# Layer 1's keys in the slots stage, bf16 counts on TensorE, and slot look-ups inside the expert stage

## The edit

The first stage makes layer 0's keys and values only (its weights are loaded first, and the values of the four batches' last 26 keys take one product job, not four). The slots stage makes layer 1's, with ScalarE and GpSimd in VectorE's place, and brings the first expert's weights. The counts come from TensorE: a bf16 difference of the selection from tile to tile is multiplied with a triangle of ones. The table, now bf16, has two more columns, and the look-up uses one comparison in place of a one-hot. The 32 look-ups move into the expert stage: those of experts 0 to 2 run at its start, that of expert e + 3 during expert e.

```diff
+def store_keys(sp, scr, l, k, b, s):
+    stack = scr[f"kst{l}"][b].rearrange("p (g h n) -> p g h n", h=HG, n=KEYS)
+    for h in range(HG):
+        r = slice(DK * h, DK * (h + 1))
+        for at, rows_of in ((0, k["high"]), (DK, k["high"]), (2 * DK, k["low"])):
+            sp.dma_start(stack[at:at + DK, :, h, :], rows_of[r, b].bitcast(F32)).then_inc(s["stored"], 16)
+KV_JOBS = 13
+def kv_products(pe, ps, k, s, banks):
+    pe.wait_ge(s["wk_in"], 16)
+    pe.wait_ge(s["ctx_in"], 16 * B)
+    for j in range(KV_JOBS):
+        bank = j % banks
+        if j >= banks:
+            pe.wait_ge(s["evacuated"], j - banks + 1)
+        if j == 8:
+            pe.wait_ge(s["wv_in"], 32)
...
 def key_value_phase(nc, a, scr, c):
...
+            load_kv_inputs(nc, sp, a, 0, k, s)
...
+            for half in range(2):
+                sp.wait_ge(s["evacuated"], 4 * half + 4)
+                for b in (2 * half, 2 * half + 1):
+                    store_keys(sp, scr, 0, k, b, s)
             sp.wait_ge(s["dlow"], 1)
...
+            for b in range(B):
+                sp.wait_ge(s["evacuated"], 8 + b + 1)
+                store_values(sp, scr, 0, k, b, s)
+            sp.wait_ge(s["cleared"], 16 * 6 * B)
+            sp.wait_ge(s["evacuated"], KV_JOBS)
+            store_tails(sp, scr, 0, k, s)
...
 def expert_slots_phase(nc, a, scr, c):
...
+            load_kv_inputs(nc, sp, a, 1, k, s)
+            sp.dma_start(c["wgu_in"][:], a["gate_upT"][0:D, :].rearrange("(k p) f -> p k f", p=P)).then_inc(s["put"], 16)
+            sp.dma_start(c["wd_in"][:], a["downT"][0:F, :].rearrange("(k p) d -> p k d", p=P)).then_inc(s["put"], 16)
...
+            for half in range(2):
+                sp.wait_ge(s["evacuated"], 4 * half + 4)
+                for b in (2 * half, 2 * half + 1):
+                    store_keys(sp, scr, 1, k, b, s)
+            sp.wait_ge(s["weights"], 1)
...
+            for b in range(B):
+                sp.wait_ge(s["evacuated"], 8 + b + 1)
+                store_values(sp, scr, 1, k, b, s)
+            sp.wait_ge(s["evacuated"], KV_JOBS)
+            store_tails(sp, scr, 1, k, s)
...
         @block.scalar
         def _(act):
             act.wait_ge(s["shifted"], 1)
             act.activation(prob[:], prob[:], ACT.Exp).then_inc(s["exped"], 1)
             act.activation(edge[:], edge[:], ACT.Exp).then_inc(s["exped"], 1)
+            act.wait_ge(s["ctx_in"], 16 * B)
...
+            for j in range(8):
+                n, half = j % 4, j // 4
+                two = slice(2 * half, 2 * half + 2)
+                act.wait_ge(s["matmul"], j + 1)
+                reached(act, s["evacuated"], j - 1)
+                for b in (2 * half, 2 * half + 1):
+                    act.activation(k["kf"][:, j % 2, b % 2, :], ps[:, j % HB, (b % 2) * KEYS:(b % 2 + 1) * KEYS],
+                                   ACT.Identity, scale=k["tau"][:, b:b + 1], bias=bkt[:, n, b:b + 1]).then_inc(s["kf"], 1)
...
         @block.vector
...
-            dve.tensor_tensor(gt[:], gt[:], eq[:], ALU.add).then_inc(s["selected"], 1)
+            dve.tensor_tensor(sel[:], gt[:], eq[:], ALU.add).then_inc(s["selected"], 1)
             dve.wait_ge(s["selected"], 1)
-            link(dve.tensor_tensor(prob[:], prob[:], gt[:], ALU.mult))
+            dve.tensor_copy(step_up[:, 0, :], sel[:, 0, :]).then_inc(s["stepped"], 1)
+            dve.tensor_tensor(step_up[:, 1:NT, :], sel[:, 1:NT, :], sel[:, 0:NT - 1, :], ALU.subtract).then_inc(s["stepped"], 1)
+            link(dve.tensor_tensor(prob[:], prob[:], sel[:], ALU.mult))
...
-            dve.tensor_tensor_scan(count[:].rearrange("p e n -> p (e n)"),
-                                   restartT[:].rearrange("p e n -> p (e n)"),
-                                   selT[:].rearrange("p e n -> p (e n)"), 0.0, ALU.mult,
-                                   ALU.add).then_inc(s["counted"], 1)
...
-            with dve.Fori(1, E // 2 - 1) as j:
-                turn(j)
...
         @block.tensor
         def _(pe):
-            pe.wait_ge(s["selected"], 1)
+            kv_products(pe, ps, k, s, HB)
+            pe.wait_ge(s["made"], MADE)
+            pe.wait_ge(s["stepped"], 2)
             for e in range(E):
-                mm = pe.transpose(ps[0:NT, e // 4, (e % 4) * P:(e % 4 + 1) * P], gt[:, :, e], c["ident"][:])
+                if e == HB * 4:
+                    pe.wait_ge(s["evacuated"], KV_JOBS)
+                mm = pe.matmul(ps[0:NT, (HB + e // 4) % 8, (e % 4) * P:(e % 4 + 1) * P], step_up[:, :, e], tri[:],
+                               start=True, stop=True)
...
 def expert_phase(nc, a, scr, c):
...
+            def one_hot(m, q):
+                reached(dve, s["look_mm"], m - 1)
+                dve.tensor_scalar(ge[q][:], c["slots"][:], c["base"][:, bass.ds(m, 1)], None,
+                                  ALU.is_ge).then_inc(s["hot"], 1)
+            def ranks(m, bank):
+                dve.wait_ge(s["look_mm"], m + 1)
+                looked = ps[:, bank:bank + 2, 0:2 * LOOK].rearrange("p b (n w) -> p b n w", w=LOOK)
...
+                dve.tensor_tensor(le[:].rearrange("p (b n) w -> p b n w", b=2), looked[:, :, :, 0:P],
+                                  four(rel).unsqueeze(3).to_broadcast([P, 2, 2, P]), ALU.is_le).then_inc(s["le"], 1)
+                dve.wait_ge(s["le"], m + 1)
+                dve.tensor_reduce(rank[:], le[:], AX, ALU.add).then_inc(s["rank"], 1)
...
+                dve.tensor_copy(c["expert_rows"][:, bass.ds(CC * m, CC)], rank[:]).then_inc(s["ranked"], 1)
+            one_hot(0, 0)
+            one_hot(1, 1)
+            ranks(0, 4)
+            split_weights(0, 0, 0)
+            one_hot(2, 0)
+            ranks(1, 6)
+            split_weights(0, 0, 1)
+            ranks(2, 0)
+            split_weights(0, 0, 2)
...
                     if not last:
                         split_weights(e + 1, 1 - q, f)
+                    if ahead and f == 1:
+                        one_hot(e + 3, 1 - q)
                 if not last:
                     token_weights(e + 1, 1 - q)
+                if ahead:
+                    ranks(e + 3, 4)
...
+            def look_up(m, q, bank):
+                pe.wait_ge(s["hot"], m + 1)
+                for n in range(CC):
+                    at = (n % 2) * LOOK
+                    mm = pe.matmul(ps[:, bank + n // 2, at:at + LOOK], ge[q][:, n * P:(n + 1) * P],
+                                   c["table"][:, bass.ds(m, 1), :].rearrange("p o w -> p (o w)"), start=True, stop=True)
+                mm.then_inc(s["look_mm"], 1)
...
                     mm.then_inc(s["gu_mm"], 1)
+                    if not last and f == 1:
+                        pe.wait_ge(s["ranked"], min(e + 3, E) if isinstance(e, int) else e + 3)
                     if not last and f >= 1:
                         transposes(e + 1, 1 - q, (2 * f - 2, 2 * f - 1), False)
...
                 down(2, range(FC))
+                if ahead:
+                    pe.wait_ge(s["xT"], DC * (e + 2))
+                    look_up(e + 3, 1 - q, 4)
                 down(3, range(FC))
```

More of the change, by code:

```diff
@@ L99, in _, with reached, kv_tables, sb @@
                                base=0, pattern=[[-1, P]], channel_multiplier=1)
+def reached(engine, sem, value):
+    if not (isinstance(value, int) and value <= 0):
+        engine.wait_ge(sem, value)
+def kv_tables(nc, ctx, tag):
+    def sb(name, shape, dt=F32):
+        return ctx.enter_context(nc.sbuf_tensor(f"{tag}_{name}", shape, dt))
+    k = {}
+    k["ctxT"], k["tailT"] = sb("ctxT", [P, DC, B, KEYS]), sb("tailT", [P, DC, B * KTAIL])
+    k["wk"], k["wv"] = sb("wk", [P, DC, D]), sb("wv", [P, DC, D])
+    k["bk"], k["bv"] = sb("bk", [P, DC]), sb("bv", [P, D])
+    k["tau"] = sb("tau", [P, B])
+    k["kf"] = sb("kf", [P, 2, 2, KEYS])
+    k["high"], k["low"] = (sb(f"k_{part}", [P, B, GROUPS, KEYS], F32R) for part in ("high", "low"))
+    k["vm"], k["vt"] = sb("vm", [P, B, D]), sb("vt", [B * KTAIL, D])
+    return k
@@ new lines, in load_kv_inputs @@
+def load_kv_inputs(nc, sp, a, l, k, s):
+    sp.dma_start(k["wk"][:], a[f"WkT{l}"].rearrange("(k p) n -> p k n", p=P)).then_inc(s["wk_in"], 16)
+    for b in range(B):
+        sp.dma_start(k["ctxT"][:, :, b, :], a["ctxT"][b].rearrange("(k p) n -> p k n", p=P)).then_inc(s["ctx_in"], 16)
+    sp.dma_start(k["tau"][:], a["tau"].partition_broadcast(P)).then_inc(s["tau_in"], 16)
+    with nc.allow_non_contiguous_dma(reason="a bias by partition"):
+        sp.dma_start(k["bk"][:], a[f"bk{l}"].rearrange("(k p) -> p k", p=P)).then_inc(s["tau_in"], 16)
+    sp.dma_start(k["wv"][:], a[f"WvT{l}"].rearrange("(k p) n -> p k n", p=P)).then_inc(s["wv_in"], 16)
+    sp.dma_start(k["bv"][:], a[f"bv{l}"].partition_broadcast(P)).then_inc(s["wv_in"], 16)
@@ new lines, in store_keys, with store_values, store_tails @@
+def store_keys(sp, scr, l, k, b, s):
[4 more added lines that the diff above has]
+            sp.dma_start(stack[at:at + DK, :, h, :], rows_of[r, b].bitcast(F32)).then_inc(s["stored"], 16)
```

(243 more changed lines are left out.)

161 lines of the change are left out of this document (46 added, 115 removed).

## The program it belongs to

```python
# both attentions read the same context, with weights of their own
k = split_heads(key @ Wk.T + bk);  v = split_heads(value @ Wv.T + bv)
scores = (q @ k.T * tau + delta) / sqrt(DK)

# expert layer
probs = softmax(x @ gate_weight.T)
topw, topi = top_k(probs, 8);  topw = topw / topw.sum(-1)
oh = one_hot(topi.reshape(-1), 32)
pos = (cumsum(oh, axis=0) * oh).sum(-1) - 1            # slot of a token in its expert
buf = zeros((32, 512, 512)).at[flat_e, pos].set(flat_x, mode='drop')
gate, up = split(einsum('ech,efh->ecf', buf, gate_up_proj))
eo = einsum('ecf,ehf->ech', silu(gate) * up, down_proj)
out = (eo.at[flat_e, pos].get(mode='fill', fill_value=0) * flat_w).sum over the 8
```

## Where the time went without the edit

| what | us |
|---|---|
| median of 3 runs (3932.35 to 3938.48) | 3937.42 |
| the profiled execution's own time | 3931.68 |
| its span | 3930.0 |
| TensorE busy in matmuls | 3518.3 (90%) |
| VectorE busy | 2744.7 (70%) |
| ScalarE busy | 1506.5 (38%) |
| GpSimd busy | 1921.5 (49%) |
| idle of TensorE before the 768 first products of gate and up | 1.6 |

### Profiler output for the unedited kernel

How to read it: one execution, slowest core, us unless ns; L and a number is a source line. 1 busy time by engine, 2 the same in 40 slices (tenths; PEclk the granted TensorE clock), 3 DMA queues, 4 the chain that set the end, 5 groups by cost and what they waited for, 6 DMA issues and landing times. The chain is left out here.

```text
span 3930.0 us, 55737 instructions
## 1 busy us (share of the span) xinstructions
PE 3518.3 (90%) x16111; PEld 2376.0 (60%) x16111; DVE 2744.7 (70%) x5462; ACT 1506.5 (38%) x5254; POOL 1921.5 (49%) x1789
## 2 busy tenths in 40 slices
PE   8599999999946799999999599999999958879998
PEld 4355555555525677777777355555555536657776
DVE  3477777777669676776767367777777758766665
ACT  0256666666610111111111166666666634211110
POOL 0255555555510567677776355555565633223322
PEclk9799999999975899999999799999999979989999
DMA  5454555555420566666666444654654447521101
GB/s 162 134 146 139 144 161 141 144 156 146 119 76 11 156 162 163 161 165 169 155 173 149 109 133 134 172 146 133 169 153 141 131 147 273 188 97 22 18 12 14
DMA packets 323310, 523.14 MB, mean 133 GB/s; under 512 B 59352, under 2 KB 104216, under 8 KB 322648
## 3 DMA queue, kind: packets, MB, share of 16 engines
q1 hardware_dynamic: 290904, 443.79, 37.9%
q0 software_dynamic: 32256, 77.65, 10.4%
HBM read 283.64 MB, written 136.96 MB: 107 GB/s over the span
## 5 line engine op out<-in xcount | busy, mean ns | idle before, releaser
L691 ACT ACTIVATE t_pr<-ps,t_negmax 128x154 f32<-128x154 f32 x2048 | 867.8, 547 | 530.8 <-DVE t_negmax L471 530.4
L414 POOL TENSOR_TENSOR t_pr<-t_pr,t_inv 128x616 f32<-128x616 f32 x512 | 639.8, 1251 | 620.7 <-DVE t_inv L486 618.1
L494 DVE COPY t_pTm<-ps 128x512 f32<-128x512 f32 x512 | 350.0, 684 | 316.7 <-PE ps L735 312.6
L785 PE MATMUL ps<-t_xnT,t_wq 128*128 128x512 f32 x1024 | 506.2, 618 | 19.4 <-ACT t_qT L612 19.1
L806 PE MATMUL ps<-t_wo,t_oT 128*128 128x512 f32 x1024 | 501.1, 613 | 7.6 <-DVE t_xs L503 6.5
L734 PEld LDWEIGHTS ps<-ident,t_pr 128*128 128x128 f32 x2048 | 318.2, 204 | 295.6 <-issue 262.5
L691 ACT ACTIVATION_READ_ACCUMULATOR t_pr<-ps,t_negmax 128x1 f32 x2048 | 471.8, 230 | 0.0
L471 DVE TENSOR_REDUCE t_negmax<-ps 128x4 f32<-128x616 f32 x512 | 403.1, 787 | 28.5 <-PE ps L722 28.0
L734 PE MATMUL ps<-ident,t_pr 128*128 128x128 f32 x2048 | 334.2, 286 | 51.2 <-DVE t_pTm L494 37.6
L722 PE MATMUL ps<-t_kst,t_stack 98*128 98x154 f32 x2048 | 340.0, 289 | 13.4 <-DMA t_stack<-t_q_low 13.0
L785 PEld LDWEIGHTS ps<-t_xnT,t_wq 128*128 128x128 f32 x1024 | 176.9, 192 | 230.1 <-issue 203.4
(11 more groups left out here) (297 smaller groups left out, 7297.0 us busy)
## 6 DMA issues: line engine op xcount, KB each, us to landing
t_stack<-t_q_high SPq DMA_DIRECT2D x1024, 64.0 KB, 2.1
e_wgu_in<-in_gate_upT SPq DMA_DIRECT2D x32, 1536.0 KB, 6.6
t_stack<-t_q_low SPq DMA_DIRECT2D x512, 64.0 KB, 2.0
x_dram<-t_xs SPq DMA_DIRECT2D x32, 1024.0 KB, 5.6
t_kst<-kst_dram SPq DMA_DIRECT2D x128, 235.8 KB
e_wd_in<-in_downT SPq DMA_DIRECT2D x32, 768.0 KB
xs_dram<-t_z SPq DMA_DIRECT2D x16, 1032.0 KB
l_z<-xs_dram SPq DMA_DIRECT2D x16, 1032.0 KB
```

The lines of the kernel that those rows point to most:

```text
L414: pool.tensor_tensor(p, p, inv[:, v, :].unsqueeze(1).to_broadcast([P, KEYS, HG]), ALU.mult).then_inc(s["normed"], 1)
L494: dve.tensor_copy(pTm[:, g % 2, :, t * P:(t + 1) * P], ps[:, 4, :].rearrange("p (h n) -> p h n", h=HG)).then_inc(s["pTm"], 1)
L691: op = act.activation(pr[:, u % 4, :, h], ps[:, 2 * (u % 2) + h // 2, at:at + KEYS], ACT.Exp, bias=negmax[:, u, h:h + 1], accum_out=total[ ...
L785: mm = pe.matmul(ps[:, A_BANK, :], wq[:, k, n * P:(n + 1) * P], xnT[:, k, :], start=(k == 0), stop=(k == DC - 1))
```

## A guess before measuring

Serial stages set the end: the store queue bounds the key and value stage and slots stage, TensorE the expert stage. 3937 - 48 - 80 + 15 = 3824 us, range 3790 to 3862.

## On the chip

New time over old: 0.9725, so faster.

The changed kernel took 3825.07 us, the median of 4 runs (3823.45 to 3830.61), against 3934.89 us for the kernel before, run beside it: a ratio of 0.9725, 95% interval 0.971 to 0.9741. The profiled execution took 3823.45 us, with a span of 3821.6 us at a mean granted clock of 0.956.

A forecast was written before the change was run, and what follows sets the result against it.

The forecast's parts named there:

- The key and value stage was to lose 48 us: First stage: layer 1's half leaves, store queue bounds the rest at 1.24 us a key-store pair; end near 72, not 120 us.
- The slots stage was to shrink from 145 to 65 us: Slots stage: look-ups (83 us) and the scan of the counts leave, the store queue ends it; 80 us less.
- The 48 key stores: Slots stage, store queue: layer 1's key stores at 0.64 us each, 31 us in all.
- The first key store: Slots stage: key stores can begin only when the first four products are out, some 22 us in.
- After the key stores: Slots stage: 20 stores of values and tails and their landing follow; the queue ends about 64 us in.
- The expert stage was to pay 15 us on TensorE: Expert stage: four bf16 look-ups an expert cost about 0.5 us on TensorE with its wait, 29 times, 15 us.
- nothing on VectorE: Expert stage: a 0.47 us comparison and some 3 us of chain fit VectorE's idle 7.4 us an expert.
- The stage's start, forecast as even: Start of the expert stage: gets ranks where it waited for weights, so no change in time.
- The loss of 5 us an expert that was feared: Expert stage: rank chain makes VectorE late, 29 experts lose 145 us in all, ending at 3954 us; slower given 0.03.

## Review

### Why the prediction was close, and where it missed

The kernel went from 3934.89 to 3825.07 us, 109.8 us faster, where 113 had been forecast (3824 us). The main cause is that work left two serial stages and cost less where it went. The slots stage (the one that picks experts and counts) shrank from 145.4 to 77.7 us, because the loop of 32 look-ups left it: put back there, in their new form, they made it 146.9 us long and the kernel 3886.62 us. The key and value stage shrank from 120.2 to 74.5 us, because layer 1's half left it: put back there, it made that stage 120.4 us long and the kernel 3845.16 us.

- The key and value stage was to lose 48 us, its end set by the pace of the key stores (a pair in 1.24 us). It lost 45.7, and the pace is the same; the stage ends when that queue does. The mechanism was right.
- The slots stage was to shrink from 145 to 65 us. This is the term that was mis-sized: it shrank to 77.7, so 67.7 us came off and not 80. The bound was named rightly, the store queue and not VectorE, which was done 22 us before the stage ended. The 48 key stores took 30.9 us as forecast (31). Wrong were the start and the end of the queue. The first key store came 28.4 us into the stage and not 22, because GpSimd's operations on the keys were slow beside VectorE's chain: the eight subtractions that make the low parts took 19.0 us in all. With that chain held back they took 6.3, and the first store came at 22.8. After the key stores the forecast had about 11 us to the end, for values, tails and their landing, and it took 18.4. It had left out the store of the routing weights, 1 MB in packets of 128 bytes, which stands in the same queue ahead of the values: their four stores took 8.64 us to issue, and 2.06 with the weights on another queue.
- The second queue did not bring those microseconds back: the key stores slowed from 30.9 to 35.9 us while the weights' packets moved, the stage lost 2.3 us, and the kernel took 3827.48 us, the same. So the order of one queue is not the only limit; the DMA engines were busy 0.94 of the time while both kinds of store moved. That the small packets of the weights are the reason is not shown, as no run stored them in larger ones.
- The expert stage was to pay 15 us on TensorE for 29 look-ups and nothing on VectorE. It paid 11.8 us from its first product on, 0.41 us an expert in place of 0.5; VectorE's idle time before its multiplication of gate and up fell from 7.4 to 5.4 us an expert and stayed positive. The stage's start, forecast as even, got 1.3 us shorter. The loss of 5 us an expert that was feared, from ranks that make VectorE late, did not come.
- That the total came so near is in part luck, because errors cancel: the slots stage fell short by 12 us and the first stage by 2, the expert stage paid 3 less and started 1 sooner, and unchanged layer 1 read 5 us shorter in the profiled execution (1723.0 us, against 1727 to 1730 in the other traces), which nothing in the change explains. The forecast also started from 3937 us, and the kernel before, run beside the changed one, took 3934.89; so the time came out 1 us off, and the gain 3.
- The two moves are worth very different amounts. With both layers' keys back in the first stage the kernel took 3845.16 us: moving the keys is worth 18 us by the ratios (each is known to about 6 us) and 16 by the stages, since they cost 30 us in the slots stage, which is 47.5 us long without them. Putting the look-ups back costs 62 us by the ratios and 56 by the stages. The two do not add up to the 110, and need not: each was taken away alone, and what VectorE's chain saves is hidden behind the keys' stores when they are there. The cheaper counts shortened that chain: without the keys it ran 43.5 us from its start to its finished table, where the old one needed 61.2; beside the keys it ran 55.6. A kernel with the new counts alone, both moves undone, was not run, so what they are worth by themselves is not shown.

### What to carry to other kernels

A stage that one engine bounds is shortened by moving work out only until its next bound: here the look-ups left VectorE, and the last 22 us of the stage are stores, those that came in with the keys and that of the routing weights. Work put on idle engines is not free while it brings its own transfers; cost the transfers, from the first input ready to the last landing, before the arithmetic. And an engine that looks idle can still be slow: cost an operation from a row in which its neighbours are as busy as they will be.

### What the runs showed of the hardware

GpSimd's operations that read SBUF and VectorE's operations with two SBUF inputs took turns. A GpSimd subtraction of 0.78 us took a median of 2.83 and up to 4.54 us beside VectorE's chain, and VectorE's operations of 2.29 us took 2.69 to 2.87 there. A cast with one input, 0.29 us with VectorE's chain held back, took 2.22. The subtraction that ran beside VectorE's reduction, which has one input, took 0.79, and a GpSimd fill, which reads nothing, took 3.50 us both ways. The Trainium skill, "SBUF — State Buffer", section "SBUF: two separate sides", says that a VectorE operation with two SBUF inputs and a GpSimd operation that reads SBUF share a pair of ports, which the one that starts first holds for its whole instruction while the other is blocked; the trace agrees, since the subtraction that met the 4.42 us scan ended only 0.58 us behind it. The store of 1 MB in 8192 packets of 128 bytes took 9.0 us to land after the key stores, 7.5 us alone in the kernel before, and 11.6 us beside the key stores.
